# Value products by four key tiles in three steps of a batch, with six exponent buffers

### What does this kernel compute?

```python
q, k, v = shape(query_states @ wq, T), shape(key_value_states @ wk, S), shape(key_value_states @ wv, S)
scores = jnp.einsum('bhtd,bhsd->bhts', q, k) + compute_bias(rel_bias, T, S)
weights = jax.nn.softmax(scores, axis=-1)
attn = jnp.einsum('bhts,bhsd->bhtd', weights, v)
# around it: layernorm(x + self_attention), layernorm(x + attn @ wo), layernorm(x + gated feed-forward)
```

### Which lines change?

The value products of four tiles are issued together, in steps 1 (tiles 8 to 11 of the batch before), 5 (tiles 0 to 3) and 9 (tiles 4 to 7), and no longer two tiles at a time in all odd steps. The products themselves are the same: 32 with 168 columns first, then 16 with 112 columns, as the profile counts them (16 and 8 for two tiles). The exponents get six buffers in place of four, and the waits are counted in fours.

```diff
-E_RING = 4
+E_RING = 6
+QUAD = 4
...
-        PAIRED = ST // 2
+        QUADS = ST // QUAD
...
-            def value_pair(g, u, t):
+            def value_quad(g, u, t):
 
                 n = batch(g, u)
-                wait(pe, s_ex, n * ST + t + 2)
+                wait(pe, s_ex, n * ST + t + QUAD)
                 if t == 0:
                     wait(pe, s_xr, n)
                     wait(pe, s_ve, 3 * n + 3)
-                for j in (t, t + 1):
+                for j in range(t, t + QUAD):
...
-                for j in (t, t + 1):
+                for j in range(t, t + QUAD):
...
-                    pv = (g, u - 1, ST - 2) if j == 1 else (g, u, j - 3)
-                    if j % 2 and live(g, pv[1]):
-                        value_pair(*pv)
+                    pv = (g, u - 1, ST - QUAD) if j == 1 else (g, u, j - 1 - QUAD)
+                    if j % QUAD == 1 and live(g, pv[1]):
+                        value_quad(*pv)
...
-                        wait(act, s_pv, b * PAIRED + j // 2 - 1)
+                        wait(act, s_pv, b * QUADS + (j - E_RING) // QUAD + 1)
...
-                        act.wait_ge(s_pv, b * PAIRED)
+                        act.wait_ge(s_pv, b * QUADS)
```

### Where does the old version spend its time?

How to read it: one execution, slowest core, us unless ns; L and a number is a source line. 1 busy time by engine, 2 the same in 40 slices (tenths; PEclk the granted TensorE clock), 3 DMA queues, 4 the chain that set the end, 5 groups by cost and what they waited for, 6 DMA issues and landing times. The chain is left out here.

```text
span 1097.4 us, 25840 instructions
## 1 busy us (share of the span) xinstructions
PE 965.7 (88%) x10410; PEld 656.4 (60%) x10410; DVE 734.5 (67%) x1777; ACT 598.9 (55%) x1059; POOL 394.3 (36%) x408
## 2 busy tenths in 40 slices
PE   6384289999999999999999999999989998699997
PEld 3263156666666666666666666666666666545564
DVE  3448177788887788788887788788877784440014
ACT  2031036666666666666666666666666666252232
POOL 6034004555544445555544445555544400000000
PEclk9757579999999999999999999999999999899999
DMA  8674914655555666555556666555555520300000
GB/s 249 158 210 113 182 58 136 188 178 162 175 179 176 195 187 189 182 176 162 175 178 183 184 199 180 183 177 163 176 178 162 153 73 2 108 0 1 1 9 25
DMA packets 57200, 158.18 MB, mean 144 GB/s; under 512 B 23906, under 2 KB 35322, under 8 KB 54010
## 3 DMA queue, kind: packets, MB, share of 16 engines
q1 hardware_dynamic: 57082, 156.54, 48.8%
HBM read 112.40 MB, written 42.63 MB: 141 GB/s over the span
## 5 line engine op out<-in xcount | busy, mean ns | idle before, releaser
L100 DVE TENSOR_REDUCE cmax<-max_ps 112x1 f32<-112x500 f32 x760 | 459.6, 620 | 168.7 <-PE max_ps L94 168.0
L759 ACT ACTIVATE e_sb<-st_ps 128x896 f32<-128x896 f32 (+1 forms) x384 | 354.3, 925 | 155.9 <-DVE st_ps L704 90.5
L94 PE MATMUL max_ps<-kst,qst 111*112 111x500 bf16 x760 | 291.4, 405 | 45.5 <-DVE cmax L102 22.5
L603 PEld LDWEIGHTS st_ps<-qst,kst 114*128 114x128 bf16 (+1 forms) x3072 | 192.9, 101 | 69.7 <-issue 41.8
L805 POOL TENSOR_TENSOR kpart<-k_left,kpart 128x500 bf16<-128x500 f32 x87 | 99.1, 1139 | 355.3 <-ACT k_left L776 350.8
L603 PE MATMUL st_ps<-qst,kst 114*128 114x112 bf16 (+1 forms) x3072 | 214.7, 213 | 6.0 <-DMA qst<-nmp 4.8
L94 PEld LDWEIGHTS max_ps<-kst,qst 111*112 111x112 bf16 x760 | 91.8, 129 | 118.8 <-DVE cmax L102 46.9
L631 PE MATMUL pv_ps<-e_sb,vals 128*32 128x168 f32 (+1 forms) x3072 | 149.4, 312 | 0.3 <-ACT e_sb L759 0.3
L675 PE MATMUL misc<-wv,ctxt 128*128 128x128 f32 (+1 forms) x768 | 108.3, 285 | 6.6 <-DMA ctxt<-in_ctxT 6.6
L675 PEld LDWEIGHTS misc<-wv,ctxt 128*128 128x128 f32 (+1 forms) x768 | 100.3, 194 | 21.9 <-ACT vals L744 11.8
L631 PEld LDWEIGHTS pv_ps<-e_sb,vals 128*32 128x32 f32 (+1 forms) x3072 | 80.2, 109 | 46.9 <-issue 34.4
(11 more groups left out here) (124 smaller groups left out, 922.7 us busy)
## 6 DMA issues: line engine op xcount, KB each, us to landing
kst<-kparts SPq DMA_DIRECT2D x192, 375.0 KB, 6.2
kparts<-kpart SPq DMA_DIRECT2D x96, 375.0 KB, 2.7
ctxt<-in_ctxT SPq DMA_DIRECT2D x32, 750.0 KB, 7.2
qst<-qslots SPq DMA_DIRECT2D x192, 28.0 KB, 6.2
qslots<-qst SPq DMA_DIRECT2D x1, 2688.0 KB, 13.7
vals<-in_ctxT SPq DMA_DIRECT2D x3, 750.0 KB, 12.9
h<-in_h SPq DMA_DIRECT2D x2, 1024.0 KB, 8.1
qst<-nmp SPq DMA_DIRECT2D x96, 1.8 KB
```

The costliest lines, as they stand in the source:

```text
L94: return nc.tensor.matmul(dst[0:TT, 0:CH], m.qst[0:M_ROW, r, p, :], m.kst[0:M_ROW, r, p, c * CH:(c + 1) * CH], start=True, stop=True)
L100: ins = nc.vector.tensor_reduce(m.cmax[:, r, c, p:p + 1], src[0:TT, (NEAR if c == 0 else 0):CH], AX.X, ALU.max)
L603: mm = nc.tensor.matmul(st_ps[0:K, j % 2, p // 4, (p % 4) * TT:(p % 4 + 1) * TT], m.kst[0:AUG, u % RING, p, j * P:j * P + K], m.qst[0:AUG, ...
L759: nc.scalar.activation(e_sb[0:K, j % E_RING, :].rearrange("p (a c) -> p a c", a=2), st_ps[0:K, j % 2, :, 0:HALF], ACT.Exp).then_inc(s_ex, 1)
```

### How fast was the old version?

| what | before |
| --- | --- |
| time, median of 3 runs (lowest to highest) | 1100.81 us (1099.06 to 1102.6) |
| the profiled execution's own time, and its span | 1099.21 us, 1097.4 us |
| TensorE busy (share of the span) | 965.7 us (88%) |
| VectorE busy | 734.5 us (67%) |
| ScalarE busy | 598.9 us (55%) |
| GpSimd busy | 394.3 us (36%) |
| mean granted TensorE clock | 0.951 |

### What happened to the run time?

Change in run time: +0.73%.

The changed kernel takes 1107.9 us (median of 5 runs, 1106.81 to 1110.45) where the kernel before took 1100.81 us. The ratio is 1.0073, with a 95% interval of 1.0051 to 1.0095: slower by about 0.7%. One of five runs of the kernel before, taken beside them, was in a slower state at 1166.12 us and is left out of the ratio.

The account below looks back on a forecast made before the run. TensorE was taken to bound steps 0 to 7 and VectorE steps 8 to 11; terms summed to about +0.5 us per batch, 16 us at most over 32 batches, 13 us taken, giving 1114 us, range 1097 to 1126 us.

Parts of the forecast that it names:

- two engines bound a batch in turn: Whole batch: in steps 0 to 7 VectorE waits for TensorE's chunks, in steps 8 to 11 TensorE waits for VectorE.
- a block of four holds TensorE for 1.7 us: Steps 1, 5 and 9: twice a pair's 0.90 us less one hand-over of 0.1 us, so each grows by 0.8 us.
- step 3 gives back 0.75 us: Without its pair, the softmax-sum product still waits for ScalarE's copy, so only about 0.75 us is won.
- step 7 gives back 0.57 us: VectorE waited only 0.57 us for the second chunk, so removing the pair wins no more than that.
- step 9 makes VectorE idle for 0.7 us: The second chunk ended only 0.09 us before VectorE wanted it; 0.8 us more on TensorE idles VectorE about 0.7 us.
- step 11 gives back 0.43 us: Without its pair, VectorE's 0.43 us of idle time in step 11 goes.
- the sum is about 0.5 us per batch: Per batch: 1.6 - 0.75 - 0.57 + 0.7 - 0.43, about +0.5 us; at most 16 us in 32 batches, 13 us taken.
- the buffers cost nothing: Six exponent buffers cover a block of four and two more, and ScalarE has slack: no cost.
- The other side: Hand-overs of 0.3 us and blocks of 1.5 us: -0.05 us per batch, earlier chunks after step 7, near 1094 us; faster 0.15.

### Why was the prediction right in its direction and too high in its size?

It said slower, 1114 us, with 1097 to 1126 us as its range; the kernel took 1107.9 us against 1100.81 us, ratio 1.0073 (1.0051 to 1.0095).

**The main cause.** A pair is the value products of two key tiles, a block of four those of four; a chunk is a score product on TensorE of which VectorE then takes the maximum. The three blocks of four lengthen steps 1, 5 and 9 of a batch by 0.76, 0.76 and 0.77 us, 2.29 us together. The three pairs that are gone took 2.70 us (0.90 each), so that the blocks save 0.41 us of TensorE's time; but with what follows from them the removed pairs give back only 1.98 us: 0.74 in step 3, 0.67 in steps 7 and 8, and 0.57 in steps 10, 11 and 0. The other 0.72 us is not returned, since by the trace TensorE then waits for ScalarE's copy in step 3 (0.48 us) and for VectorE's maxima in steps 7 to 0 (0.25 us in step 8 for one). The batch grows by 2.29 - 1.98 = 0.31 us, 24.69 to 25.00 us.

The larger part of this comes from the third block, which stands in steps 8 to 11, where VectorE was busy but for one gap of 0.43 us and TensorE waited for it; there VectorE now waits 0.72 us for the block. With that block alone put back as two pairs in steps 9 and 11 a batch took 24.76 us (and the kernel 1104.45 us), so the third block carries 0.24 of the 0.31 us. And with VectorE's work cut in both kernels (half of each maximum's columns, no near-key operation, no store of the maxima) the same regrouping made the regular batch shorter, 23.14 to 22.98 us.

**The steps of the prediction.**

- That two engines bound a batch in turn, TensorE in steps 0 to 7 and VectorE in steps 8 to 11: right but for its edge. With VectorE's work cut, the batch with pairs fell from 24.69 to 23.14 us; steps 2 to 7 stayed as they were, and all of the fall was in steps 8 to 11 and in steps 0 and 1 behind them. Step 0 fell by 0.34 us, so it belongs to VectorE's part; in the kernel before, a weight load of TensorE waits 0.53 us for a maximum there.
- That a block of four holds TensorE for 1.7 us, 0.8 more than a pair: 1.66 us, 0.76 more. Two pairs took 1.80 us, so a merged hand-over is worth 0.14 us, and 0.10 had been taken.
- That step 3 gives back 0.75 us, since the softmax-sum product then waits for ScalarE's copy: 0.74 us, with a wait of 0.48 us in the trace. The close fit is in part luck: the product starts 0.85 us earlier in its step, and 0.11 us is lost again between it and the next score products (0.49 us before, 0.60 after). No run took this wait away, so the trace alone speaks for it.
- That step 7 gives back 0.57 us, the idle time of VectorE ahead of its second maximum: 0.67 us. This term was too small, because two maxima back to back take 1.26 us, less than twice the 0.68 us that each took alone.
- That step 9 makes VectorE idle for 0.7 us: 0.72 us, and the step grew by 0.77.
- That step 11 gives back 0.43 us: steps 10, 11 and 0 together gave 0.57. Of this, 0.05 in step 10 came also with pairs put back in steps 9 and 11, and so not from the pair of step 11; the other 0.52 us is the gap and the same kind of error, as without the gap the maxima close up.
- That the sum is about 0.5 us per batch, 16 us at most and 13 us likely: this is the step that failed in size. Its terms add up to 0.55 us; measured it is 0.31 us. The give-backs of steps 7 and 11 were put too small by 0.10 and 0.14 us, and the blocks of steps 1 and 5 too long by 0.04 us each; that step 9 was put 0.07 us too short took some of this back. And the 0.31 us came in about 28 batches and not in 32.
- That the buffers cost nothing: right; six buffers with pairs took 1099.87 us, ratio 0.9999 (0.9977 to 1.0021).

The other side, a time near 1094 us from hand-overs of 0.3 us, did not come: a hand-over is worth 0.14 us. Even three of them make only 0.42 us per batch, and with VectorE's work cut 0.16 us of that remained. That rival's own sum, -0.05 us per batch, stands for less than 2 us; most of its way to 1094 us had no price.

The end of the run added something that the prediction left out, and by chance this brought the time nearer to the forecast. In the last batch there are no chunks to fill TensorE, and the last block has to wait for the exponents of its last tile. From the timelines, the last products before and after, and after also the exponents of the last two tiles:

```profile
931.98 0.78 PE L631 MATMUL pv_ps<-e_sb,vals 128*32 128x168 f32 x16 [0.29 <-ACT e_sb L759]
```

```profile
937.73 1.72 ACT L760 ACTIVATE e_sb<-st_ps 128x896 f32<-128x896 f32 x2 [1.20 <-PE st_ps L604]
...
939.50 1.35 PE L632 MATMUL pv_ps<-e_sb,vals 128*32 128x168 f32 x32 [1.41 <-ACT e_sb L760]
```

With pairs, only tiles 10 and 11 were left to multiply by then; a block of four waits 1.41 us and still has all of tiles 8 to 11 ahead of it. The exponents come later as well, for ScalarE waits 1.20 us for score products that stand behind the third block. From the last bias addition to the last softmax-sum product it takes 16.24 us in place of 14.43: 1.8 us once per run. The batch before the last took 23.22 us in place of 22.58, 0.6 us more.

### What carries over to other kernels?

Fewer and larger blocks save hand-overs (0.14 us each here), but what counts is which engine is the bound in each step where work leaves and where it arrives: time taken out of a step was returned here only up to the next engine's own pace (1.98 of 2.70 us), while the time put in was paid in each of the three steps (2.29 us). Write the change as a table of steps, with the wait that ends last in each, before and after. Leave small blocks where another engine is the bound and has to be fed in time, as VectorE in steps 8 to 11 here. That alone does not make merging pay: with both remaining blocks in TensorE's own steps a batch still took 24.76 us against 24.69 with pairs. It paid, by 0.16 us, only where the work of the other engine was cut.

### What did the runs show of the hardware?

The hand-over between chunks and value products is small but visible. After a chunk the first value weights load with an idle time of 0.22 us before them, and the chunk behind the products loads after 0.17 us, as the block in step 5 of the changed kernel shows; a block of four takes 1.66 us where two pairs took 1.80, so merging saves 0.14 us.

```profile
514.72 1.01 PEld L632 LDWEIGHTS pv_ps<-e_sb,vals 128*32 128x32 f32 x32 [0.22 <-issue]
...
516.38 0.13 PEld L95 LDWEIGHTS max_ps<-kst,qst 111*112 111x112 bf16 x1 [0.17 <-issue]
```

The page "TensorEngine Tiling (Array Packing)" of the Trainium skill says in its section "Key Properties" that changing the tiling mode drains TensorE. The trace agrees with a cost at that place: the value products go to 32 columns of the array, the chunks to 112; no run separates this drain from other parts of the hand-over.

The kernel before has one irregular wait in the middle of its trace, of TensorE for the DMA of the maxima rows:

```profile
821.88 0.57 PE L603 MATMUL st_ps<-qst,kst 114*128 114x112 bf16 x8 [2.13 <-DMA qst<-nmp]
```

That batch took 26.72 us, and the next one 26.06 us at a granted clock of 0.94, where the others show 1.00. The run with six buffers and pairs shows the same wait (2.1 us) at nearly the same place, but with no longer batch behind it. With the third block put back as two pairs there is one of 0.84 us, elsewhere in the run, and in the middle of the changed kernel's trace none is above 0.24 us. So it makes the two spans differ by about 3.4 us less (26.72 + 26.06 - 2 x 24.69) than the regular batches and the longer end would give. Why it comes, and whether it comes in every run of the kernel before, stays open.
